# A cross-network tower on one core: the dense features' product in the top layer as one float32r product

**Profile.** One profiled execution on the slowest core, in us unless ns is written; L12 is line 12 of the kernel. 1 busy time (PEld: TensorE's weight loads), 2 busy tenths in 40 slices (PEclk: granted clock), 3 DMA queues, 4 the chain that ended last, 5 costly groups with the idle time before them and its releaser, 6 DMA issues.

```text
span 647.4 us, 13181 instructions
## 1 busy us (share of the span) xinstructions
PE 631.8 (98%) x2601; PEld 471.1 (73%) x2601; DVE 545.2 (84%) x1698; ACT 432.5 (67%) x1369; POOL 491.5 (76%) x502
## 2 busy tenths in 40 slices
PE   6889999999999999999999999999999999999998
PEld 6665777777777777777777777776777776777674
DVE  3777999898889899999989898987998898887672
ACT  3644676876767767767677676775676776685661
POOL 6787788989888888888898888868888975567000
PEclk9899999999999999999999999999999999999999
DMA  6441405041221304040504122140505041320000
GB/s 233 115 127 45 146 5 156 2 130 29 87 71 44 114 12 146 12 147 3 155 3 124 35 79 80 34 124 3 156 3 151 8 125 31 137 108 1 1 0 2
DMA packets 34461, 48.26 MB, mean 75 GB/s; under 512 B 8044, under 2 KB 16165, under 8 KB 34188
## 3 DMA queue, kind: packets, MB, share of 16 engines
q1 hardware_dynamic: 29292, 46.75, 22.8%
q0 software_dynamic: 5152, 1.32, 2.4%
HBM read 45.52 MB, written 2.52 MB: 74 GB/s over the span
## 4 chain that ended last, share of the span: by engine, by line
PE 82%; POOL 5%; DMA 4%; issue 3%; SPq 2%; DVE 2%; ACT 1%; DVEq 0%; POOLq 0%; ACTq 0%
PE Y L955 19%; PE Y L957 19%; PE Y L956 19%; PE X L882 11%; PE MISC L916 5%; DMA w<-x_scratch 2%; POOL emb L440 2%; PE Y L1062 1%; PE Y L1060 1%; PE Y L1061 1%; PE Y L1084 1%; POOL emb L434 1%; PE Y L1050 1%; DVE accd L766 1%; POOL sum L469 1%
## 5 line engine op out<-in xcount | busy, mean ns | idle before, releaser
L766 DVE SCALAR_TENSOR_TENSOR accd<-Y,x0t,accd 128x128 f32<-128x128 f32 x1216 | 334.5, 340 | 29.2 <-PE Y L957 27.0
L590 ACT ACTIVATE prod<-Y,x0t 128x128 f32<-128x128 f32 x1024 | 290.4, 376 | 40.3 <-PE Y L957 38.5
L955 PE MATMUL Y<-w1h,x1h 128*128 128x512 f32 (+1 forms) x640 | 289.4, 452 | 0.5 <-DVE accd L766 0.3
L957 PE MATMUL Y<-w1h,x1l 128*128 128x512 f32 (+1 forms) x640 | 247.2, 386 | 0.0
L956 PE MATMUL Y<-w1l,x1h 128*128 128x512 f32 (+1 forms) x640 | 247.1, 386 | 0.0
L434 POOL DMA_INDIRECT emb<-in_tables,rows_now x140 | 135.8, 970 | 35.4 <-issue 24.0
L955 PEld LDWEIGHTS Y<-w1h,x1h 128*128 128x128 f32 x640 | 120.4, 188 | 42.5 <-DVE accd L766 10.7
L956 PEld LDWEIGHTS Y<-w1l,x1h 128*128 128x128 f32 x640 | 120.6, 188 | 40.6 <-issue 15.1
L957 PEld LDWEIGHTS Y<-w1h,x1l 128*128 128x128 f32 x640 | 120.2, 188 | 24.1
L560 ACT COPY G<-MISC 128x320 f32 (+1 forms) x64 | 47.3, 740 | 82.8 <-PE MISC L916 81.9
L469 POOL TENSOR_TENSOR sum<-sum,accd 128x512 f32<-128x512 f32 x64 | 83.3, 1302 | 22.6 <-DVE accd L766 20.7
(11 more groups left out here) (129 smaller groups left out, 391.3 us busy)
## 6 DMA issues: line engine op xcount, KB each, us to landing
w<-x_scratch SPq DMA_DIRECT2D x90, 256.0 KB
w<-x_scratch SPq DMA_DIRECT2D x30, 252.0 KB
w<-x_scratch SPq DMA_DIRECT2D x45, 78.0 KB
w<-in_w SPq DMA_DIRECT2D x1, 2496.0 KB, 8.7
emb<-in_tables,rows_now POOLq DMA_INDIRECT x140
x_scratch<-emb SPq DMA_DIRECT2D x42, 48.8 KB
w<-x_scratch SPq DMA_DIRECT2D x6, 192.0 KB
G<-in_w SPq DMA_DIRECT2D x1, 1024.0 KB, 5.0
```

Source lines behind the costliest of these rows:

```text
L590: done = nc.scalar.activation(prod[:, par, a, i * M:(i + 1) * M], Y[(k * NG + g) % NY][:, i * M:(i + 1) * M], ACT.Copy, scale=x0t[:, k, f: ...
L766: nc.vector.scalar_tensor_tensor(out=acc, in0=src, scalar=x0t[:, k, f:f + 1], in1=other, op0=ALU.mult, op1=ALU.add).then_inc(acc_step, 1)
L955: nc.tensor.matmul(out_y, x1h[:, here], w1h[:, cols], start=True, stop=False)
L957: nc.tensor.matmul(out_y, x1l[:, here], w1h[:, cols], start=False, stop=True).then_inc(y_done, 1)
```

**Timings so far.**

| what | value |
|---|---|
| median time of three runs | 649.34 us |
| the profiled execution: its own time, its span | 649.21 us, 647.4 us |
| TensorE busy | 631.8 us, 98% of the span |
| VectorE, GpSimd, ScalarE busy | 545.2, 491.5, 432.5 us |
| chain that ended last: TensorE's share | 82% |
| line 704, a VectorE multiply of 128x512 float32 | 668 ns mean |
| loads, issue to landing: W2 (2496 KB), W_top1 (768 KB), W_top2 (512 KB) | 8.7, 9.7, 3.8 us |
| issue of W2, W_top1, dense, W_top2 | 559.74, 560.51, 567.75, 568.21 us |
| first product of the top layer (line 934) | 574.3 us |
| the twelve products of line 934 (first and second layer's sums, dense), first to last start | 574.3 to 603.9 us |

**Task.**

```
e = stack of 39 embedding rows per sample          # B=512, F=39, D=16
x0 = xk = e
for W in (f0, f1, f2):                             # 3 cross layers, 128 features each
    z = einsum('bfd,bgd->bfgd', x0, xk)            # all products of fields
    xk = einsum('bpd,pm->bmd', z, W);  outs.append(xk)
z = sum over d of concat(outs)                     # (512, 384)
h = concat([z, dense_ctx], axis=1)                 # (512, 400): 16 dense features
h = relu(h @ W_top1 + b_top1)                      # (512, 512)
h = relu(h @ W_top2 + b_top2)                      # (512, 256)
y = h @ W_top3                                     # (512, 1)
```

**Patch.** The dense features and their weights are each loaded three times, at partitions 0, 32 and 64, of the tiles `dense` and `wt1[:, 3]`. ScalarE copies rows 0 to 95 of both to float32r; VectorE replaces the features' first part and the weights' third part by the rest (value less its float32r copy). One float32r product over the 96 rows replaces each padded float32 product. The first of them moves in the last chunk from tile 1, group 7 to tile 2, group 7. The load of W2 and its waits move behind the loads of the top weights; every top product still waits for all of the top loads, now eleven in place of seven.

```
-LAYER_AT = {(1, 3): (0, 0), (1, 7): (1, 0)}
+LAYER_AT = {(1, 3): (0, 0), (2, 7): (1, 0)}
+DENSE_HIGH_AT, DENSE_LOW_AT = (1, 3), (2, 3)
+DENSE_STEP, DENSE_ROWS = 32, 96
+DENSE_LOW, DENSE_W_LOW = slice(0, 32), slice(64, 96)
...
-        CONST_DMAS, MLP_DMAS = 2, 7
+        CONST_DMAS, MLP_DMAS = 2, 11
...
+            sp.wait_ge(pairs_used, NCH * ZT)
+            w_top1 = args["W_top1"]
+            sp.dma_start(wt1[:, 0:3, :], w_top1[0:3 * M, :].rearrange("(k p) n -> p k n", p=128)).then_inc(mlp_in, 16)
+            sp.wait_ge(pad_clear, 2)
+            for at in range(0, DENSE_ROWS, DENSE_STEP):
+                sp.dma_start(wt1[at:at + KD, 3, :], w_top1[3 * M:3 * M + KD, :]).then_inc(mlp_in, 16)
+                sp.dma_start(dense[at:at + KD, :], args["dense"]).then_inc(mlp_in, 16)
+            sp.dma_start(wt2[:, :, :], args["W_top2"].rearrange("(k p) n -> p k n", p=128)).then_inc(mlp_in, 16)
             sp.wait_ge(pairs_ready, NCH * ZT)
             sp.wait_ge(squares_ready, NCH - 1)
             sp.wait_ge(x0c_in, (NCH - 1) * (16 * SQ_COPIES) + 16)
             sp.wait_ge(spread_in, NCH * 16)
             sp.wait_ge(xt_done, NCH)
             sp.dma_start(w2[:, :, :].rearrange("p f m -> p (f m)"), args["w2"]).then_inc(w2_in, 16)
-            sp.wait_ge(pairs_used, NCH * ZT)
-            w_top1 = args["W_top1"]
-            sp.dma_start(wt1[:, 0:3, :], w_top1[0:3 * M, :].rearrange("(k p) n -> p k n", p=128)).then_inc(mlp_in, 16)
-            sp.wait_ge(pad_clear, 2)
-            sp.dma_start(wt1[0:KD, 3, :], w_top1[3 * M:3 * M + KD, :]).then_inc(mlp_in, 16)
-            sp.dma_start(dense[0:KD, :], args["dense"]).then_inc(mlp_in, 16)
-            sp.dma_start(wt2[:, :, :], args["W_top2"].rearrange("(k p) n -> p k n", p=128)).then_inc(mlp_in, 16)
...
+                        if last and (k, a) == DENSE_HIGH_AT:
+                            act.wait_ge(mlp_in, 16 * MLP_DMAS)
+                            nc.scalar.copy(dense_halves[0:DENSE_ROWS, :], dense[0:DENSE_ROWS, :])
+                            nc.scalar.copy(wd_halves[0:DENSE_ROWS, :], wt1[0:DENSE_ROWS, 3, :]).then_inc(dense_high, 1)
...
+                        if last and (k, g) == DENSE_LOW_AT:
+                            dve.wait_ge(dense_high, 1)
+                            nc.vector.tensor_tensor(dense_halves[DENSE_LOW, :], dense[DENSE_LOW, :],
+                                                    dense_halves[DENSE_LOW, :].bitcast(fp32), ALU.subtract)
+                            nc.vector.tensor_tensor(wd_halves[DENSE_W_LOW, :], wt1[DENSE_W_LOW, 3, :],
+                                                    wd_halves[DENSE_W_LOW, :].bitcast(fp32), ALU.subtract
+                                                    ).then_inc(dense_low, 1)
...
             def first_layer(part, m):
 
-                src, kt = [(out0[:, :], 0), (dense[:, :], 3), (G[:, F, :], 1), (out2[:, :], 2)][part]
+                if part == 1:
+                    pe.wait_ge(dense_low, 1)
+                    return nc.tensor.matmul(H1P[m][:, :], wd_halves[0:DENSE_ROWS, m * 128:(m + 1) * 128],
+                                            dense_halves[0:DENSE_ROWS, :], start=False, stop=False)
+                src, kt = [(out0[:, :], 0), None, (G[:, F, :], 1)][part]
                 return nc.tensor.matmul(H1P[m][:, :], wt1[:, kt, m * 128:(m + 1) * 128], src,
-                                        start=(part == 0), stop=(part == 3))
+                                        start=(part == 0), stop=False)
```

More of the change, by code:

```diff
@@ L141, in tower_kernel @@
         w0_halves = sb("w0_halves", [128, M], f32r)
+        dense_halves = sb("dense_halves", [128, B], f32r)
+        wd_halves = sb("wd_halves", [128, H1], f32r)
         x1h = sb("x1h", [128, CHUNK], f32r)
@@ L252, in tower_kernel @@
         w0_high = sem("w0_high")
+        dense_high = sem("dense_high")
+        dense_low = sem("dense_low")
         w0_low = sem("w0_low")
```

**Forecast.** TensorE was taken to bound the kernel; the gain of at most 0.63 us was given back by the new preparation, its next group starting near 586.45 instead of 586.04: about +0.4 us, so 649.7 us, range 648.4 to 651.2 (8 in 10).

**After the run.** Run time stayed within half a per cent, up by 0.31%.

The changed kernel takes 651.24 us (median of 20 runs, 648.99 to 653.98) beside 649.24 us before (20 runs); the ratio is 1.0031, with an interval of 1.0019 to 1.0043. It is slower by 0.3%, about 2.0 us; the interval is 1.2 to 2.8 us.

A forecast was written before the change was run, and what follows sets the result against it.

The forecast's parts named there:

- Its direction: Whole kernel: about 0.4 us slower; chance of slower by over 0.5% 0.07, within 0.5% 0.90, faster 0.03.
- its chain: Last chunk: ScalarE's copies end near 581.0 us, VectorE's subtractions near 586.2, TensorE starts its next group near 586.45.
- the term for the new work on VectorE: Last chunk: two subtractions at about 0.6 us each, behind groups ending near 585.0 us, end near 586.2.
- the 1 us of the forecast: Last chunk: TensorE reaches the moved dense product at about 585.2 us and waits about 1 us for the subtractions.
- The wait for W_top2: First top product, at 574.3 us: if W_top2, sharing queues with W2, took 9.7 us behind it, time near 654 us.
- the three dense products behind the chunk: Behind the last field product: cheaper by 0.63 us each, they only lengthen the wait for the last x2 and G.
- W2 behind the top weights: Load of W2, moved later: lands long before its first use, so no cost.
- The gain inside the chunk: Last chunk: the first dense product, 0.86 to 0.23 us, can shift everything behind it by at most 0.63 us.

**Why the prediction came out wrong.**

The prediction was 649.7 us, 0.4 us slower, with a range up to 651.2; measured were 651.24 us beside 649.24, 2.0 us slower. Its direction and its chain (ScalarE's copies, VectorE's subtractions, TensorE waiting for them) were right, and the size of the loss was not.

**The main cause** is a block of 2.4 us on VectorE, the two subtractions that form the low parts, in the middle of the last chunk. TensorE, which bounds the chunk, waited 1.21 us there for the second subtraction. Leaving the two subtractions out, beside a kernel otherwise alike, took 1.66 us off the stretch from the last chunk's start to the store (83.60 to 81.94 us; both kernels have a semaphore of its own for W_top2). The wait of the chunk's first top product for W_top2 makes up 0.57 us: without that wait the stretch went from 84.17 to 83.60 us. All else together, the cheaper products included, is worth 0.26 us of gain (81.94 us against 82.20 before). The three give 1.66 + 0.57 - 0.26 = 1.97 us, which is the traced loss, from one execution of each kernel. How near this comes to the usual loss is open: the shorter runs of the two kernels, 17 and ten of 20, lie only 1.0 us apart by their medians.

**The step that failed** is the term for the new work on VectorE: "Two subtractions, about 0.6 us each, end near 586.2". They took 0.67 and 1.68 us. In the time of the trace before (the trace after is 1.46 us earlier) they ended at 587.55 us, 1.35 us later than forecast; 0.2 us of it is a later start and 1.08 us the long second one. The next group then started at 588.01 us, where the forecast had 586.45 and the kernel before 586.04. That TensorE waited 1.21 us for them, close to the 1 us of the forecast, is luck: it came to the product about 1.1 us later than forecast, 0.8 us of it through the wait for W_top2. In a run without that wait it stood 1.39 us at the product. The second subtraction started while GpSimd's add was running, and ended 0.55 us behind that add's end; in all five traces with the two back to back it was 0.54 to 0.55 us. With the two subtractions in the other order the second one was again the slow one, 1.66 us; moved to where GpSimd's add was not running yet, it took 0.68 us, and the stretch shrank by 0.93 us.

The Trainium skill has a rule for this: its page "SBUF — State Buffer", section "SBUF: two separate sides", says that VectorE and GpSimd share one pair of ports as an exclusive lock: a VectorE operation with both inputs in SBUF and a GpSimd operation that reads SBUF keep each other out, and whichever starts first has it for the whole instruction. The traces agree, both ways: 1.68 us against 0.67 for VectorE when it came second, and 1.65 us against 1.28 for GpSimd's add when that came second.

The trace before could have shown it. Line 704, VectorE's forming of the pairs, is two kinds there (each with its count, and the duration in ns as minimum, median and maximum):

```profile
L704 DVE TENSOR_TENSOR pairs<-w,SPREAD x80: 545/675/689, 28.7 to 543.8; 128x512 f32<-128x512 f32 x75, 128x384 f32<-128x384 f32 x5
L704 DVE TENSOR_TENSOR pairs<-w x16: 553/1769/2310, 33.5 to 546.0; 126x512 f32<-126x512 f32 x15, 126x384 f32<-126x384 f32 x1
```

The first kind, which the 668 ns of the table before are for, has one input in PSUM (SPREAD); the second has both in SBUF, as the subtractions have, and its median is 1769 ns. The forecast's 0.6 us, for which it names no row, is near the first kind; the second would have been the one to price by.

**The wait for W_top2** was named as the way to a slower time, at about 654 us, and left out of the sum. It came, at 0.96 us, by another road than was feared: not by sharing the queues with W2, which was issued behind it (from the end of its issue W_top2 took 3.5 us to land, before 3.4), but by its own issue. Four more small loads ahead of it put its issue 2.24 us later in the stretch than before, and the issue took 1.43 us instead of 0.42. The low parts were late in any case, so the wait cost 0.57 us, not 0.96. It is not there in every execution: in two traces that kept the common wait and had W_top2 issued in 0.42 and 0.43 us the same product waited 0.21 us and not at all. What a semaphore of its own saves in a usual execution is therefore less than 0.57 us and was not measured by itself.

**What held**: the three dense products behind the chunk gave nothing. They became faster, and TensorE waited 0.47 us for the last x2 and 0.55 us for G instead; that stretch shrank by 0.08 us. W2 behind the top weights was waited for in none of the seven traces that have it there. That its place was harmless is read from the traces; it was not put back alone.

**The gain inside the chunk** was put at no more than 0.63 us. Rid of the product and of the load's wait, tile 1 shrank by 0.48 us, from 9.00 to 8.52, not by the 0.86 us of the product taken out: ScalarE works through tile 1 without a gap, and near the tile's end two of TensorE's products, elsewhere 0.23 us apart, stand 0.52 us apart, where the bank that TensorE needs is one that ScalarE frees. That ScalarE is the reason is read from the order, it was not tried. The product itself then takes 0.25 us in tile 2 (7.48 against 7.23 us).

**And moving the product alone was no cure**: with the first dense product put behind the chunk and the load's wait removed, the kernel took 649.52 us, and the stretch was still 0.63 us over before, since VectorE, late by its block, kept a bank of PSUM from TensorE in the next tile (0.85 us). VectorE's idle time in the last tile before was 0.85 + 0.22 = 1.07 us:

```profile
590.03 1.13 DVE L766 SCALAR_TENSOR_TENSOR accd<-Y,x0t,prod 128x128 f32<-128x128 f32 x4 [0.85 <-PE Y L957]
...
593.45 2.93 DVE L766 SCALAR_TENSOR_TENSOR accd<-Y,x0t,accd 128x128 f32<-128x128 f32 x11 [0.22 <-PE Y L957]
```

As an estimate, what the added work exceeds this idle time by comes off TensorE: 2.36 - 1.07 = 1.29 us for the two subtractions back to back, and 1.35 - 1.07 = 0.28 us with the second one moved. That tile grew by 1.16 and by 0.20 us.

**What to carry to other kernels.**

Before work is moved from the engine that bounds to another, price the new work by the rows of the same form: the same operation, with its operands in the same memories, beside the same neighbours. Here a VectorE subtraction with both inputs in SBUF cost its own time plus, nearly, what was left of a GpSimd add that ran already. Such work goes where GpSimd is idle, or is about to start an add that can wait, with VectorE's PSUM work in between. And look at waits on a common count of loads: in the execution as changed the first user paid 0.96 us for a load that it did not use. A semaphore of its own takes away that risk; that it pays is not shown, since in the four traces with one W_top2 landed at most about 0.35 us behind the product's start.

**What the runs showed of the hardware.**

VectorE's subtractions, with both inputs in SBUF, and GpSimd's adds held each other up by waiting, not by slowing down: across five executions with the subtractions back to back, the second took 1.66 to 1.69 us against 0.67 to 0.68 for the first, and ended 0.54 to 0.55 us behind the end of GpSimd's add, whether it had begun 0.16 or 0.53 us into it. VectorE's products with an input in PSUM kept their pace beside such an add (four in 1.11 us).

The issue of a load is not a fixed price. In bursts of eight loads from one queue most issues took 0.31 to 0.52 us, but in seven traces of eight-load bursts six had one of the last two issues at 0.94 to 1.43 us. Once it was W_top2's, and TensorE waited 0.96 us; five times it was W2's behind it, which nothing waited for. Why is open.

The time up to the last chunk varies from run to run by more than this change is worth: the chunk's first MISC product stood at 562.18 us in one trace and at 566.00 in another. In an execution with 565.42 us the mean granted clock of the first 50 us, right behind the launch, was 0.93 of 2.4 GHz, so a part of them ran at 1.2 GHz; in the one with 562.18 us it was 1.00. From 50 us on it was 1.00 in both.
